# Layers stage: the second MLP product in f16 halves instead of f32, two bias rows added as one

## The edit

The hidden units are kept in a ring of four f32 blocks. ScalarE makes a high f16 half of each block after the GELU of the next; VectorE makes the low halves, two ahead of each of the first four convolutions. The second product is three f16 products of 256 columns for each f32 one, with the hidden block as the outer loop, each block awaited by itself. w2 is scaled and split once at the start, with a scale of its own and one for the hidden units; the sum after the MLP multiplies by the product of the scales. The rows ln1_b and mlp_b2 are summed once, and GpSimd adds one row where it added two.

```diff
-        w2 = s.sb("w2", [P, HK, D])
+        w2 = s.sb("w2", [P, 2, HK, D], FP16)
...
-        hid = s.sb("hid", [P, HK, W])
+        hid = s.sb("hid", [P, RING, W])
+        hid_halves = s.sb("hid_halves", [P, 2, HK, W], FP16)
...
# GpSimd, front
-                    nc.gpsimd.tensor_tensor(x3[:, slot], x3[:, slot], row(1), ALU.add).then_inc(x3_ready, 1)
-
-                    pool.wait_ge(x3_ready, done(i))
-                    pool.wait_ge(x4_ready, done(i - SLOTS))
-                    nc.gpsimd.tensor_tensor(x3b[:, slot], x3[:, slot], row(2), ALU.add).then_inc(x3b_ready, 1)
+                    nc.gpsimd.tensor_tensor(x3b[:, slot], x3b[:, slot], row(1), ALU.add).then_inc(x3b_ready, 1)
...
# VectorE, set-up
+                nc.vector.tensor_tensor(rows[:, 1], rows[:, 1], rows[:, 2], ALU.add)
-                for n, w in enumerate((w1_scaled, wp_whole)):
+                for n, w in enumerate((w1_scaled, wp_whole, w2_whole)):
...
+                dve.wait_ge(w2_high, 1)
+                nc.vector.tensor_tensor(w2[:, 1].rearrange("p k n -> p (k n)"), w2_whole, w2[:, 0].rearrange("p k n -> p (k n)"),
+                                        ALU.subtract).then_inc(weights_ready, 1)
...
# VectorE, after_mlp
-                        last = nc.vector.tensor_tensor(x4[:, bb * NT // 2:(bb + 1) * NT // 2],
-                                                       p_y[bb][:, :].rearrange("p (c n) -> p c n", n=D),
-                                                       x3b[:, slot, bb * NT // 2:(bb + 1) * NT // 2], ALU.add)
+                        js = slice(bb * NT // 2, (bb + 1) * NT // 2)
+                        last = nc.vector.scalar_tensor_tensor(out=x4[:, js].rearrange("p c n -> p (c n)"), in0=p_y[bb][:, :],
+                                                              scalar=hid_cols[:, 1:2], in1=x3b[:, slot, js].rearrange("p c n -> p (c n)"),
+                                                              op0=ALU.mult, op1=ALU.add)
...
-                def convolve_first(i, slot):
-                    convolve(i, range(4))
+                def low_hidden(i, numbers):
+
+                    for k in numbers:
+                        dve.wait_ge(hid_high, done(i * HK + k))
+                        nc.vector.scalar_tensor_tensor(out=hid_halves[:, 1, k], in0=hid[:, k % RING], scalar=hid_cols[:, 0:1],
+                                                       in1=hid_halves[:, 0, k], op0=ALU.mult, op1=ALU.subtract).then_inc(hid_split, 1)
+
+                def low_two(n):
+                    return lambda i, slot: low_hidden(i, range(2 * n, 2 * n + 2))
+
+                def convolve_one(n):
+                    return lambda i, slot: convolve(i, range(n, n + 1))
...
-                turns(dve, [(copy_modes_turned, 0), (third_stats, 2), (front, 0), (convolve_first, 3), (split_xn, 2),
+                mixed = [stage for n in range(4) for stage in ((low_two(n), 1), (convolve_one(n), 3))]
+                turns(dve, [(copy_modes_turned, 0), (third_stats, 2), (front, 0), *mixed, (split_xn, 2),
                             (convolve_rest, 3), (front_scale, 0), (after_mlp, 1), (copy_x2, 0), (scale_h, 1)], NP)
...
# ScalarE, set-up and mlp
+                nc.scalar.activation(w2_whole, w2_whole, ACT.Copy, scale=scale_cols[:, 2, 2:3]).then_inc(w2_scaled, 1)
+                act.wait_ge(w2_scaled, 1)
+                nc.scalar.activation(w2[:, 0].rearrange("p k n -> p (k n)"), w2_whole, ACT.Copy).then_inc(w2_high, 1)
...
+                def high_hidden(i, k):
+
+                    act.wait_ge(gelu_done, done(i * HK + k))
+                    nc.scalar.activation(hid_halves[:, 0, k], hid[:, k % RING], ACT.Copy, scale=hid_cols[:, 0:1]).then_inc(hid_high, 1)
+
                 def mlp(i, slot):
 
                     act.wait_ge(down_done, done(i - 1))
                     for k in range(HK):
                         act.wait_ge(up_done, done(i * HK + k))
-                        nc.scalar.activation(hid[:, k], p_h[k % 2][:, :], ACT.Gelu, bias=bias_up[:, k:k + 1], scale=up_scale)\
+                        act.wait_ge(hid_split, done(i * HK + k - RING))
+                        nc.scalar.activation(hid[:, k % RING], p_h[k % 2][:, :], ACT.Gelu, bias=bias_up[:, k:k + 1], scale=up_scale)\
                             .then_inc(gelu_done, 1)
+                        if k > 0:
+                            high_hidden(i, k - 1)
+                    high_hidden(i, HK - 1)
...
# TensorE
-                def mlp_down(i, blocks):
-                    for j in blocks:
-                        for k in range(HK):
-                            last = nc.tensor.matmul(p_y[j // 2][:, (j % 2) * D:(j % 2 + 1) * D], hid[:, k, j * P:(j + 1) * P],
-                                                    w2[:, k], start=(k == 0), stop=(k == HK - 1))
+                def mlp_down(i, bb):
+
+                    for k in range(HK):
+                        pe.wait_ge(hid_split, done(i * HK + k))
+                        for half_bank in range(2):
+                            j = bb * NT // 2 + half_bank
+                            for m, (of_w, of_x) in enumerate(HALVES):
+                                last = nc.tensor.matmul(p_y[bb][:, half_bank * D:(half_bank + 1) * D],
+                                                        hid_halves[:, of_x, k, j * P:(j + 1) * P], w2[:, of_w, k],
+                                                        start=(half_bank + k + m == 0), stop=(k == HK - 1 and m == 2),
+                                                        skip_group_check=True)
                     return last
 
                 def mlp_down_first(i, slot):
 
-                    pe.wait_ge(gelu_done, done(i * HK + HK - 1))
...
-                    mlp_down(i, range(NT // 2))
+                    mlp_down(i, 0)
...
-                    mlp_down(i, range(NT // 2, NT)).then_inc(down_done, 1)
+                    mlp_down(i, 1).then_inc(down_done, 1)
```

More of the change, by code:

```diff
@@ L403, in layers @@
     NW = 4 * H2 * D + H2 * 2 * NH
-    ROW_SCALE, WEIGHT_MAX = 1024.0, 16384.0
+    ROW_SCALE, WEIGHT_MAX, HID_MAX = 1024.0, 16384.0, 32768.0
+    RING = 4
     assert ROW_SCALE * math.sqrt(D) < 65504
@@ L419, in layers @@
         bias_up = s.sb("bias_up", [P, HK])
[L420 to L426, removed]
+        maxes = s.sb("maxes", [P, 4])
+        mins = s.sb("mins", [P, 4])
+        all_max = s.sb("all_max", [4, 1])
+        diag = s.sb("diag", [4, 4])
+        ones = s.sb("ones", [4, P])
+        scale_cols = s.sb("scale_cols", [P, 4, 4])
+        hid_cols = s.sb("hid_cols", [P, 4])
         bab = s.sb("bab", [2 * NH, 1])
@@ L432, in layers @@
         x2 = s.sb("x2", [P, NT, D])
-        x3 = s.sb("x3", [P, SLOTS, NT, D])
         x3b = s.sb("x3b", [P, SLOTS, NT, D])
@@ L458, in layers @@
         p_proj = p_inv + p_y + p_inv + p_y + p_y[0:1]
-        w1_whole = hid[:, 0:HK // 2].rearrange("p k w -> p (k w)").rearrange("p (c n) -> p c n", c=H2)
-        w1_scaled = hid[:, HK // 2:HK].rearrange("p k w -> p (k w)")
+        w1_whole = res[:].rearrange("p s c n -> p (s c n)").rearrange("p (c n) -> p c n", c=H2)
+        w1_scaled = x3b[:].rearrange("p s c n -> p (s c n)")
+        w2_whole = xn[:].rearrange("p s c n -> p (s c n)")
         wp_whole = conv_out[:].rearrange("p k w -> p (k w)")[:, 0:NW]
@@ L478, in layers @@
         normed = [s.sem(f"normed{n}") for n in range(3)]
-        x3_scaled, x3_ready, x3b_ready = s.sem("x3_scaled"), s.sem("x3_ready"), s.sem("x3b_ready")
+        x3_scaled, x3b_ready = s.sem("x3_scaled"), s.sem("x3b_ready")
         x2_turned, x2t_ready = s.sem("x2_turned"), s.sem("x2t_ready")
         up_done, gelu_done, down_done, x4_ready = s.sem("up_done"), s.sem("gelu_done"), s.sem("down_done"), s.sem("x4_ready")
+        hid_high, hid_split, w2_scaled, w2_high = s.sem("hid_high"), s.sem("hid_split"), s.sem("w2_scaled"), s.sem("w2_high")
+        scales_known = s.sem("scales_known")
         h_scaled, h_ready = s.sem("h_scaled"), s.sem("h_ready")
@@ L504, in _ @@
                 sp.dma_start(w1_whole, d["w1"].rearrange("(c p) n -> p c n", p=P)).then_inc(loaded, 16)
-                sp.dma_start(w2[:], d["w2"].rearrange("(c p) n -> p c n", p=P)).then_inc(loaded, 16)
+                sp.dma_start(w2_whole.rearrange("p (c n) -> p c n", c=HK), d["w2"].rearrange("(c p) n -> p c n", p=P)).then_inc(loaded, 16)
                 sp.dma_start(wp_whole[:, 0:4 * H2 * D].rearrange("p (k c n) -> p k c n", k=4, c=H2),
@@ L543, in _ @@
             def _(pool):
-                for sm in (mix_copied, x3_ready, x3b_ready, h_ready):
+                for sm in (mix_copied, x3b_ready, h_ready):
                     pool.sem_inc(sm, HEAD_START)
@@ L599, in _ @@
             def _(dve):
-                for sm in (mix_t_ready, x2t_ready, x2_ready, x2_split, xn_split, x3_scaled, x4_ready, h_scaled, conv_done):
+                for sm in (mix_t_ready, x2t_ready, x2_ready, x2_split, xn_split, x3_scaled, x4_ready, h_scaled, conv_done, hid_split):
```

(43 more changed lines are left out.)

## The computation

```python
x = x + residual
x = layernorm(x, ln1_g, ln1_b)
h = jax.nn.gelu(x @ mlp_w1 + mlp_b1, approximate=False)
x = x + h @ mlp_w2 + mlp_b2
x = layernorm(x, ln2_g, ln2_b)
...
h = h + attn(layernorm(h))     # q, k, v: short convolution over 4 tokens of x @ W + b, then silu
```

## Baseline

| what | value |
|---|---|
| median of 3 runs | 4098.94 us |
| the profiled execution, time | 4096.38 us |
| its span | 4094.6 us |
| PE busy | 3677.9 us (90%) |
| DVE busy | 3359.1 us (82%) |
| ACT busy | 2105.1 us (51%) |
| POOL busy | 2429.6 us (59%) |
| 1200 to 1600 us (layers): PE, DVE, ACT, POOL busy | 379.75, 296.37, 276.11, 124.16 us |
| 2000 to 2200 us (scan): PE, DVE, ACT, POOL busy | 194.82, 195.38, 98.92, 170.23 us |

### Profiler output for the unedited kernel

How to read it: one execution, slowest core, us unless ns; L and a number is a source line. 1 busy time by engine, 2 the same in 40 slices (tenths; PEclk the granted TensorE clock), 3 DMA queues, 4 the chain that set the end, 5 groups by cost and what they waited for, 6 DMA issues and landing times. The chain is left out here.

```text
span 4094.6 us, 63804 instructions
## 1 busy us (share of the span) xinstructions
PE 3677.9 (90%) x15535; PEld 2369.8 (58%) x15535; DVE 3359.1 (82%) x4535; ACT 2105.1 (51%) x4289; POOL 2429.6 (59%) x2930
## 2 busy tenths in 40 slices
PE   8985999999999999639999999999999999994777
PEld 7883655556565655315555555555555555663665
DVE  5554667777776767679999999999999999994998
ACT  2111666666666766544445454544445454443554
POOL 5522232333323232148888888888888888762886
PEclk9996999999999999869999999999999999997899
DMA  3321243333333343430010101001010110003885
GB/s 108 119 72 56 50 84 71 78 79 77 80 70 87 65 87 69 82 111 25 18 57 23 51 23 44 31 15 59 23 44 31 35 39 15 21 0 83 219 225 159
DMA packets 643638, 274.84 MB, mean 67 GB/s; under 512 B 549217, under 2 KB 573426, under 8 KB 643570
## 3 DMA queue, kind: packets, MB, share of 16 engines
q1 hardware_dynamic: 630770, 253.17, 24.2%
q10 hardware_dynamic: 8704, 16.78, 1.5%
q0 software_dynamic: 4096, 4.20, 0.6%
HBM read 137.75 MB, written 136.32 MB: 67 GB/s over the span
## 5 line engine op out<-in xcount | busy, mean ns | idle before, releaser
L1281 ACT ACTIVATE scan_S<-scan_S,scan_alpha 128x256 f32<-128x256 f32 x2048 | 788.3, 448 | 864.3 <-DVE scan_Sq L1348 627.1
L1204 POOL TENSOR_TENSOR scan_uk<-scan_u,scan_qk 128x512 f32<-128x512 f32 x1024 | 1105.6, 1101 | 84.4 <-POOL scan_u L1194 79.4
L1458 PE MATMUL scan_S<-scan_uk,scan_ident 128*128 128x512 f32 x2048 | 1027.4, 617 | 93.2 <-POOL scan_uk L1204 59.8
L1470 PE MATMUL scan_p_o<-scan_Sq,scan_ident 128*128 128x256 f32 x4096 | 966.8, 379 | 0.0
L1470 PEld LDWEIGHTS scan_p_o<-scan_Sq,scan_ident 128*128 128x128 f32 x4096 | 778.4, 190 | 322.7 <-issue 243.1
L1338 DVE TENSOR_TENSOR scan_Sk<-scan_S,scan_qk 128x1024 f32<-128x1024 f32 x512 | 626.2, 1223 | 29.8 <-PE scan_S L1458 25.4
L1342 DVE TENSOR_REDUCE scan_r<-scan_Sk 128x64 f32<-128x1024 f32 x512 | 627.0, 1225 | 19.6 <-issue 1.1
L1458 PEld LDWEIGHTS scan_S<-scan_uk,scan_ident 128*128 128x128 f32 x2048 | 344.9, 189 | 513.4 <-POOL scan_uk L1204 408.7
L1348 DVE TENSOR_TENSOR scan_Sq<-scan_S,scan_qk 128x1024 f32<-128x1024 f32 x512 | 621.2, 1213 | 2.0 <-PE scan_S L1458 2.0
L924 PE MATMUL lay_p_y<-lay_w,lay_hid 128*128 128x256 f32 x2048 | 457.2, 381 | 33.0 <-ACT lay_hid L829 33.0
L924 PEld LDWEIGHTS lay_p_y<-lay_w,lay_hid 128*128 128x128 f32 x2048 | 384.1, 190 | 98.3 <-issue 45.9
(11 more groups left out here) (202 smaller groups left out, 4749.8 us busy)
## 6 DMA issues: line engine op xcount, KB each, us to landing
scratch_qkv<-lay_conv_out SPq DMA_DIRECT2D x384, 128.0 KB, 3.4
scan_qk<-scratch_qkv SPq DMA_DIRECT2D x128, 256.0 KB, 2.8
scratch_residual<-emb_x SPq DMA_DIRECT2D x64, 256.0 KB, 2.0
lay_res<-scratch_residual ACTq DMA_DIRECT2D x32, 512.0 KB, 4.1
scratch_hidden<-lay_h SPq DMA_DIRECT2D x32, 512.0 KB, 3.7
scratch_gate<-lay_gate SPq DMA_DIRECT2D x32, 512.0 KB, 4.6
scan_v<-scratch_qkv SPq DMA_DIRECT2D x64, 256.0 KB, 3.6
scratch_o<-scan_o SPq DMA_DIRECT2D x8, 2048.0 KB, 7.9
```

The source lines that it names most:

```text
L1204: nc.gpsimd.tensor_tensor(uk[x][:, gs], us, over_d(1, slot, at, t), ALU.mult).then_inc(uk_ready[x], 1)
L1281: last = nc.scalar.activation(S[x][:, g], S[x][:, g], ACT.Copy, scale=alpha[:, x * GC + g, bass.ds(n, 1)])
L1458: last = nc.tensor.matmul(S[x][:, bank * 2:bank * 2 + 2].rearrange("p g e d -> p (g e d)"), ident[:], uk[x][:, bank * 2:bank * 2 + 2].rear ...
L1470: last = nc.tensor.matmul(p_o[slot][:, 0:2 * G * DH], ident[:], Sq[:, slot, e].rearrange("p t g d -> p (t g d)"), start=(e == 0), stop=(e ...
```

## Forecast, written ahead of the run

VectorE's way to the x2 split, which releases TensorE's end of turn, was taken to bound the layers loop: 127 us over about 31 turns plus some 8 us set-up, 4099 + 135 = 4234 us; 8 in 10 between 4165 and 4295.

## Timing with the edit

New time over old: 1.0289, so slower.

The kernel after takes 4216.88 us (median; 4215.19 to 4222.38) where the kernel before takes 4098.31 us in the same comparison: ratio 1.0289, 95% interval 1.0271 to 1.0307. It is 119 us slower. The profiled execution has a span of 4220.6 us, 126.0 us more than before.

What follows compares the result with a forecast made beforehand.

Steps and rivals of the forecast that it cites:

- TensorE's product shrinks from 14.3 to 10.6 us a turn: Second product in the layers: 96 f16 instructions replace 64 f32 ones, 3.7 us less a turn, only making TensorE wait.
- 1.1 us of slack: Between the end of VectorE's x2 split and TensorE's x2 transposes: about 1.1 of the 1.4 us is slack for VectorE.
- Eight operations, 4.9 to 6.0 us: VectorE ahead of the x2 split: eight more 128x512 operations a turn, each 0.61 to at most 0.75 us.
- The turn grows by these minus 1.1 us of slack: Layers loop: VectorE's added operations less the slack lengthen a turn by 3.8 to 4.9 us; 127 us over about 31 turns.
- Set-up 8 us: Setting up w2 once: two reductions and a subtraction over 2048 elements add some 8 us.
- TensorE then waits for the x2 split: End of the turn: TensorE, with its shorter product, waits for VectorE's x2 split before turning x2 and doing all projections.
- The rival: VectorE's operations fit its waits, TensorE's sum sets the turn: 3.5 us a turn saved, about 3995 us; faster: chance 0.10.

## Review

### Why the prediction was right

The time lies where it was forecast (4234 us forecast, 4217 measured) and for the main reason given: the eight operations by which VectorE makes the low halves of the hidden blocks lengthen its way to the x2 split (the low half of x2), behind which TensorE's last part of the turn is released. With these operations left out and all else of the change kept, the kernel took 4058 us, 39.83 us a turn instead of 44.82; with eight such operations put into the kernel before, and nothing else of the change, it took 4274 us, 46.35 us a turn instead of 40.95. That is the main cause, shown from both sides. That the number came so close is in part luck: several terms were off and made up for each other.

Step by step:

- *TensorE's product shrinks from 14.3 to 10.6 us a turn, but this is not on the way.* At the full clock 96 products take 2 x 5.40 = 10.8 us. In the kernel after they took 13.0 us, since TensorE's clock fell behind its waits, and the turn did not follow that saving. With the low halves left out and the clock back at 0.99, the mean turn got 1.12 of the 3.5 us: it fell from 40.95 to 39.83 us, where VectorE's loop held it. In the 28 turns that hold all stages it got 0.94 us, near the 1.1 us of slack that had been read from the trace.
- *Eight operations, 4.9 to 6.0 us.* They took 5.65 us a turn. The lower bound, half of the 1217 ns of an operation of twice the size, was too low: one of 512 elements takes 743 ns in the mean, and 706 ns of busy time, since two in a row overlap a little. It also reads its scalar from a tile where the larger one has a constant, and the runs do not part that from the size.
- *The turn grows by these minus 1.1 us of slack, about 4.1, over 31 turns 127 us.* Here two terms were mis-sized. The operations lengthened VectorE's stretch up to the x2 split by 4.87 us in the mean of the 28 full turns, not by 5.65: from the start of a convolution's last operation to the start of the next one's first it was 0.87 us before and is 2.00 with a pair of low halves of 1.41 us in between, so a pair costs 1.13 us and fills a pause that was there. And only 0.32 us of slack took off from that, not 1.1: TensorE reached the x2 transposes 1.20 us after the split in the mean before and still 0.88 us after it now. So a full turn grew by 4.55 us. Against that the first three turns, in which no convolution runs and VectorE holds nothing up, became 7.5 us shorter, which the prediction did not have. 28 x 4.55 - 7.5 is 120 us, close to 127 by chance.
- *Set-up 8 us.* The first turn began 6.6 us later.
- *TensorE then waits for the x2 split.* This step was too narrow. It waited for that split in only 4 of 14 turns. In all 14 it waited for the xn split, the low half of xn earlier in VectorE's order (2.3 us), and for low halves in the first half of the product (3.5 us a turn). After the xn split it has its own transposes and half of the product to do. At the full clock it would be done with them before the x2 split, but behind these waits the half product took up to 7.46 us instead of 5.40, and in most turns TensorE comes to the x2 transposes from there. That costs about 0.8 us of a full turn (an estimate: the mean gap of 0.88 us between the split and the transposes, less the 0.06 that it is where TensorE waits for the split). Since the xn split also stands behind the eight operations, the sum was little hurt in this kernel. With the operations added to the kernel before, that chain with the f32 product is the longer one: 5.4 us a turn instead of the 4.6 that the x2 split alone gives.
- The sum after the MLP, a second gate just behind the x2 split, was not in the prediction either. With the x2 split moved ahead of three convolutions, and all work kept, TensorE's x2 transposes started 3 us earlier in the turn and its later projections waited 4.4 us for that sum; the kernel took 4271 us, 54 more.

The rival, that the new operations fit into VectorE's waits and TensorE's own sum sets the turn (3995 us), fell: even without any low half on VectorE the time was 4058 us.

### What to carry to other kernels

Two engines that hand work to each other once a turn share one loop, however busy each looks; a cheaper product on one of them is worth only the slack of the other (here 0.9 of 3.5 us in a full turn), and every operation that it costs the other counts nearly in full (5.65 us of operations cost a full turn 5.5 us, by the kernel after with and without them). Follow the loop through each engine's queue in its order, and list all points where one waits for the other: behind the first gate a second may stand a few microseconds later, so moving an operation past the first shifts the wait. Take the turns that fill the pipeline apart from the full ones, as a change can move them in opposite ways. An operation of half the size took more than half the time (743 against 1217 ns); read the price from a row of the same size and form.

### What the runs showed of the hardware

TensorE's clock fell where it had been made to wait. In the kernel before it was granted 1.00 in the layers, after 0.94 to 0.96 between 520 and 1600 us, and without the low halves 0.99. With the x2 split moved ahead of three convolutions, twelve products of 512 columns behind a wait of 4.4 us took 5.30 us in one turn, with weight loads 0.43 us apart; without the wait they take 2.75. These are the two levels: 512 columns in 427 ns are 1.2 GHz, in 216 ns 2.4 (in the kernel after, twelve such products start 2.59 us after the twelve before them). The Trainium skill, TensorE: Matmul & The Clock Gate (Wait — 56ns, not 53.3ns?), gives the same two spacings, 426.7 and 215.7 ns at 512 columns, and the 0.43 us and 216 ns here agree with them.

A tap of VectorE with two inputs in SBUF took 2727 ns instead of 752 where it started during GpSimd's addition: it began at 1242.58 us, 0.35 us after the addition, and ended 0.6 us after that did (1244.75). In the kernel after, that addition runs beside the sum out of PSUM and the statistics, and no tap took over 754 ns. The Trainium skill, SBUF — State Buffer (Who interferes with whom), states that a VectorE instruction with two SBUF inputs contends with a GpSimd instruction that reads SBUF, and that issue order decides which of the two is blocked; this tap, the later one, agrees: it ended 0.6 us behind the addition. It took about 2 us more in each turn there.

ScalarE's table load for GELU now starts after the wait for the first block (at 1232.32 us, after 2.75 us of waiting) where it ran ahead of it before (1238.30 to 1239.58 us, the first GELU waiting for TensorE 1.39 us more). The first GELU of the turn comes 1.35 us later (4.60 us after the copy instead of 3.25), and TensorE waits 0.9 us a turn for GELU in the first product. That wait was still there with the low halves left out (14.0 us in 15 turns), where VectorE set the turn.
